# Reordering the last turn of an expert FFN and its final combine, with filler products between

## The edit

The last `turn` now stands ahead of the `down` of the group before, with `g1T` in two buffers. The products of `combine` go round three pairs of banks where there were two. The copies of pairs are shared: even ones on VectorE, odd ones on ScalarE. `gather_pair` runs two pairs ahead and stands behind `combine`. In three places PE computes products of the identity into a bank that nobody reads (3, 4 and 2 of them). The stores are in finer batches. `pair_y` and the scaled second images (`out_part`) move to other buffers.

```diff
-STORE_CUT = (0, 4, 8, 12, 14, 16)
+STORE_CUT = (0, 2, 4, 6, 8, 10, 12, 14, 15, 16)
+DEEP = 3
...
-        g1T = carve(128, 1, FT, 128)
+        g1T = carve(128, 2, FT, 128)
...
-        fin_ps = [(bank(6)[0:TOK, 0:D], bank(0)[0:TOK, 0:D]), (bank(7)[0:TOK, 0:D], bank(1)[0:TOK, 0:D])]
+        fin_ps = [[bank(n)[0:TOK, 0:D] for n in pair] for pair in ((6, 0), (7, 1), (4, 5))]
+        warm_ps = bank(0)[:, 0:128]
...
+            def keep_going(n):
+                for _ in range(n):
+                    nc.tensor.matmul(warm_ps, ident, ident, start=True, stop=True)
+
-            for q in range(MG + 1):
+            for q in range(MG):
                 if q:
                     turn(q - 1)
-                if q < MG:
-                    up(q)
+                up(q)
                 if q >= 2:
                     turn_back(q - 2)
+                if q == MG - 1:
+                    turn(q)
                 if q:
                     down(q - 1)
+            turn_back(MG - 2)
+            down(MG - 1)
+            keep_going(3)
             turn_back(MG - 1)
-
+            keep_going(4)
             pe.wait_ge(yT_taken, MG)
...
             def combine(p):
-                pe.wait_ge(pair_taken, p + 1)
-                if p >= 2:
-                    pe.wait_ge(out_done, p - 1)
-                    pe.wait_ge(out_scaled, p - 1)
+                pe.wait_ge(pair_taken[p % 2], p // 2 + 1)
+                if p >= DEEP:
+                    pe.wait_ge(out_done, p - DEEP + 1)
+                    pe.wait_ge(out_scaled, p - DEEP + 1)
                 for b in range(2):
                     rows = slice(SLOTS * b, SLOTS * b + SLOTS)
-                    last = nc.tensor.matmul(fin_ps[p % 2][b], combT[rows, p, :], pair_y[rows, p % 4, :], start=True, stop=True)
+                    last = nc.tensor.matmul(fin_ps[p % DEEP][b], combT[rows, p, :], pair_y[rows, p % 4, :], start=True, stop=True)
                 last.then_inc(fin_done, 1)
 
             gather_pair(0)
+            gather_pair(1)
+            keep_going(2)
             for p in range(HB):
-                if p + 1 < HB:
-                    gather_pair(p + 1)
                 combine(p)
+                if p + 2 < HB:
+                    gather_pair(p + 2)
...
             for p in range(HB):
-                ve.wait_ge(pair_done, p + 1)
-                if p >= 4:
-                    ve.wait_ge(fin_done, p - 3)
-                nc.vector.tensor_copy(pair_y[:, p % 4, :], pair_ps[p % 2]).then_inc(pair_taken, 1)
+                if p % 2 == 0:
+                    ve.wait_ge(pair_done, p + 1)
+                    if p >= 4:
+                        ve.wait_ge(fin_done, p - 3)
+                    nc.vector.tensor_copy(pair_y[:, p % 4, :], pair_ps[0]).then_inc(pair_taken[0], 1)
                 if p:
                     add_first(p - 1)
             add_first(HB - 1)
...
+            for p in range(HB):
+                if p % 2:
+                    ac.wait_ge(pair_done, p + 1)
+                    if p >= 4:
+                        ac.wait_ge(fin_done, p - 3)
+                    nc.scalar.activation(pair_y[:, p % 4, :], pair_ps[1], ACT.Copy).then_inc(pair_taken[1], 1)
+                if p:
+                    scale_second(p - 1)
+            scale_second(HB - 1)
```

More of the change, by code:

```diff
@@ L199, in fusion_program @@
         g1 = carve(128, 1, FF)
-        g1T = carve(128, 1, FT, 128)
+        g1T = carve(128, 2, FT, 128)
         y2 = carve(128, 2, D)
-        pair_y = carve(2 * SLOTS, 4, D)
+        pair_y = g1.rearrange("p a (r d) -> p (a r) d", d=D)
+        out_part = g1T[0:TOK, 0].rearrange("p j n -> p (j n)").rearrange("p (r d) -> p r d", d=D)
         psum = ctx.enter_context(nc.psum_tensor("psum", [128, 8 * 512], f32))
@@ L268, in fusion_program @@
         fc1_done, gelu_done, h1T_done, h1T_taken, fc2_done, y2_done = (sem(n) for n in ("fc1_done", "gelu_done", "h1T_done", "h1T_taken", "fc2_done", "y2_done"))
-        yT_done, yT_taken, pair_done, pair_taken = sem("yT_done"), sem("yT_taken"), sem("pair_done"), sem("pair_taken")
+        yT_done, yT_taken, pair_done = sem("yT_done"), sem("yT_taken"), sem("pair_done")
+        pair_taken = [sem("pair_taken0"), sem("pair_taken1")]
         fin_done, out_done, stored = sem("fin_done"), sem("out_done"), sem("stored")
@@ L654, in down @@
                             w = down_w[chunk_of["down", 2 * q + i // 2] % RING]
-                            last = nc.tensor.matmul(y2_ps[32 * i:32 * i + 32, :], g1T[:, 0, j, 32 * i:32 * i + 32], w[:, i % 2, j, :],
+                            last = nc.tensor.matmul(y2_ps[32 * i:32 * i + 32, :], g1T[:, q % 2, j, 32 * i:32 * i + 32], w[:, i % 2, j, :],
                                                     start=False, stop=(j == FT - 1), tile_position=(0, 32 * i), skip_group_check=True)
@@ L685, in gather_pair @@
                 if p >= 2:
-                    pe.wait_ge(pair_taken, p - 1)
+                    pe.wait_ge(pair_taken[p % 2], p // 2)
                 for j in range(2):
@@ L876, in add_first, with take_turned, take_slots @@
                 ve.wait_ge(fin_done, p + 1)
-                nc.vector.scalar_tensor_tensor(h[:, 2 * p, :], fin_ps[p % 2][0], rsum2[:, 2 * p:2 * p + 1], h[:, 2 * p, :], ALU.mult, ALU.add).then_inc(out_done, 1)
-            for q in range(MG):
+                nc.vector.scalar_tensor_tensor(h[:, 2 * p, :], fin_ps[p % DEEP][0], rsum2[:, 2 * p:2 * p + 1], h[:, 2 * p, :], ALU.mult, ALU.add).then_inc(out_done, 1)
+            def take_turned(q):
                 ve.wait_ge(h1T_done, q + 1)
-                if q:
-                    ve.wait_ge(fc2_done, q)
-                else:
+                if q >= 2:
+                    ve.wait_ge(fc2_done, q - 1)
+                if q == 0:
                     ve.wait_ge(s["y_done"], NG)
-                nc.vector.tensor_copy(g1T[:, 0].rearrange("p a b -> p (a b)"), h1T_ps).then_inc(h1T_taken, 1)
+                nc.vector.tensor_copy(g1T[:, q % 2].rearrange("p a b -> p (a b)"), h1T_ps).then_inc(h1T_taken, 1)
+            def take_slots(q):
                 ve.wait_ge(fc2_done, q + 1)
@@ L889, in _ @@
                 nc.vector.tensor_copy(y2[:, q % 2, :], y2_ps).then_inc(y2_done, 1)
-            for p in range(HB):
-                ve.wait_ge(pair_done, p + 1)
-                if p >= 4:
-                    ve.wait_ge(fin_done, p - 3)
-                nc.vector.tensor_copy(pair_y[:, p % 4, :], pair_ps[p % 2]).then_inc(pair_taken, 1)
+            for q in range(MG - 1):
+                take_turned(q)
+                if q < MG - 2:
+                    take_slots(q)
+            take_turned(MG - 1)
+            take_slots(MG - 2)
+            take_slots(MG - 1)
+            for p in range(HB):
+                if p % 2 == 0:
[3 more added lines that the diff above has]
+                    nc.vector.tensor_copy(pair_y[:, p % 4, :], pair_ps[0]).then_inc(pair_taken[0], 1)
                 if p:
@@ L1068, in _, with scale_second @@
             ac.wait_ge(rsum2_done, 1)
-            for p in range(HB):
+            def scale_second(p):
                 ac.wait_ge(fin_done, p + 1)
@@ L1073, in _ @@
                 n = 2 * p + 1
-                nc.scalar.activation(g1T[0:TOK, 0].rearrange("p a b -> p (a b)")[:, D * (p % 4):D * (p % 4) + D], fin_ps[p % 2][1], ACT.Copy,
-                                     scale=rsum2[:, n:n + 1]).then_inc(out_scaled, 1)
+                nc.scalar.activation(out_part[:, p % 4, :], fin_ps[p % DEEP][1], ACT.Copy, scale=rsum2[:, n:n + 1]).then_inc(out_scaled, 1)
+            for p in range(HB):
[7 more added lines that the diff above has]
+            scale_second(HB - 1)
         @block.gpsimd
@@ L1265, in _ @@
                 n = 2 * g + 1
-                nc.gpsimd.tensor_tensor(h[:, n, :], g1T[0:TOK, 0].rearrange("p a b -> p (a b)")[:, D * (g % 4):D * (g % 4) + D], h[:, n, :], ALU.add).then_inc(out_added, 1)
+                nc.gpsimd.tensor_tensor(h[:, n, :], out_part[:, g % 4, :], h[:, n, :], ALU.add).then_inc(out_added, 1)
 _OUT = (B, TOK, D)
```

## What the kernel has to compute

```python
dispatch_w = softmax(logits, axis=-1)
combine_w = softmax(logits, axis=-2)
y = einsum('btd,bst->bsd', xn, dispatch_w)
y = einsum('sio,bsi->bso', fc1_weight, y) + fc1_bias
y = gelu(y, approximate=False)
y = einsum('sio,bsi->bso', fc2_weight, y) + fc2_bias
out = einsum('bsd,bst->btd', y, combine_w)      # then h = h + out
```

## Baseline

| | before |
|---|---|
| median of 3 runs | 492.09 us (491.23 to 493.43) |
| profiled execution, its own time | 492.17 us |
| its span | 490.4 us |
| TensorE busy | 425.1 us (87%) |
| granted TensorE clock, last 2 of 40 slices | 5 and 5 tenths |
| granted TensorE clock, the 5 slices ahead of them, in order | 9, 9, 8, 9 and 9 tenths |
| a 128x128 product's instruction (L418), x540, busy | 65.0 us |
| stores of 4 pairs, issue to landing | 4.1 us |

### Its profile

The page is one execution under the profiler, slowest core; times in us unless marked ns, Lnnn a source line. Parts: engine busy times, 40 slices in busy tenths (PEclk is TensorE's granted clock), DMA queues, the critical chain, the costliest instruction groups (busy, mean ns, idle before and its releaser), DMA issues.

```text
span 490.4 us, 9404 instructions
## 1 busy us (share of the span) xinstructions
PE 425.1 (87%) x3634; PEld 300.8 (61%) x3634; DVE 242.7 (49%) x517; ACT 159.3 (32%) x470; POOL 153.5 (31%) x304
## 2 busy tenths in 40 slices
PE   6998897997899599999999988899988776777895
PEld 3446564876585399999999975355444443344552
DVE  0187996899982458776867751021121111111253
ACT  1176103063013337666676663212211111112122
POOL 0047775677750235454544440000000000000042
PEclk9999998899999579999999995999998999989955
DMA  8962044720024698000002040599999999999234
GB/s 271 367 222 67 1 162 141 249 99 2 3 98 132 225 424 363 1 3 1 2 1 98 2 170 26 204 420 425 419 421 420 422 424 421 422 421 422 88 106 121
DMA packets 27231, 101.58 MB, mean 207 GB/s; under 512 B 4527, under 2 KB 15793, under 8 KB 18353
## 3 DMA queue, kind: packets, MB, share of 16 engines
q1 hardware_dynamic: 25457, 100.81, 52.8%
q0 software_dynamic: 1728, 0.16, 0.7%
HBM read 92.25 MB, written 8.70 MB: 206 GB/s over the span
## 4 chain that ended last, share of the span: by engine, by line
PE 63%; DVE 13%; DMA 13%; ACT 4%; issue 3%; SPq 2%; POOL 1%; POOLq 0%; DVEq 0%; ACTq 0%
DMA arena<-weights 12%; DVE arena L754 8%; PE psum L514 6%; PE psum L632 6%; PE psum L436 5%; PE psum L524 5%; PE psum L655 4%; PE psum L611 4%; PE psum L418 4%; PE psum L444 4%; PE psum L406 3%; DVE psum L751 3%; PE psum L535 3%; PE psum L698 3%; PE psum L563 3%
## 5 line engine op out<-in xcount | busy, mean ns | idle before, releaser
L418 PE MATMUL psum<-arena 128*128 128x128 f32 x540 | 65.0, 281 | 13.4 <-DVE arena L754 9.8
L418 PEld LDWEIGHTS psum<-arena 128*128 128x128 f32 x540 | 62.2, 151 | 18.4 <-DVE arena L754 11.9
L754 DVE TENSOR_TENSOR arena<-arena,psum 128x2304 f32<-128x2304 f32 x27 | 68.9, 2553 | 7.5 <-PE psum L418 6.7
L1266 POOL TENSOR_TENSOR arena<-arena 113x192 f32<-113x192 f32 x16 | 9.4, 588 | 183.1 <-ACT arena L1074 183.1
L889 DVE COPY arena<-psum 128x192 f32<-128x192 f32 x16 | 5.7, 358 | 121.1 <-PE psum L655 121.1
L611 PE MATMUL psum<-arena 128*32 128x384 f32 (+1 forms) x384 | 37.3, 458 | 20.5 <-issue 18.8
L1062 ACT ACTIVATE arena<-psum 128x768 f32<-128x768 f32 x16 | 13.0, 811 | 121.9 <-PE psum L632 121.8
L632 PE MATMUL psum<-arena 128*32 128x384 f32 x512 | 51.2, 517 | 0.0
L655 PE MATMUL psum<-arena 128*32 128x192 f32 x768 | 35.6, 327 | 6.0 <-DMA arena<-weights 6.0
L655 PEld LDWEIGHTS psum<-arena 128*32 128x32 f32 x768 | 27.2, 110 | 12.7 <-issue 8.4
L632 PEld LDWEIGHTS psum<-arena 128*32 128x32 f32 x512 | 19.3, 116 | 25.4 <-issue 25.4
(11 more groups left out here) (156 smaller groups left out, 745.5 us busy)
## 6 DMA issues: line engine op xcount, KB each, us to landing
arena<-weights SPq DMA_DIRECT2D x64, 1152.0 KB, 24.4
far_d<-arena SPq DMA_DIRECT2D x3, 1152.0 KB, 8.4
arena<-far_d SPq DMA_DIRECT2D x3, 1152.0 KB, 5.1
arena<-x_halo SPq DMA_DIRECT2D x2, 1296.0 KB, 11.4
arena<-x_cols SPq DMA_DIRECT2D x2, 1152.0 KB, 7.4
off_d<-arena SPq DMA_DIRECT2D x3, 768.0 KB, 4.6
out<-arena SPq DMA_DIRECT2D x3, 672.0 KB, 4.1
arena<-txt SPq DMA_DIRECT2D x1, 1848.0 KB
```

The lines of the kernel that those rows point to most:

```text
L418: last = nc.tensor.matmul(acc[:, 128 * n:128 * n + 128], piece(c, wt, slice(128 * half, 128 * half + 128)), ident, is_transpose=True, star ...
L754: nc.vector.tensor_tensor(pixels(prod_v[:, n % PRODS]), window(ck, i, j), bcast_c(tap_w), ALU.mult).then_inc(prod_v_done, 1)
```

## Forecast, written ahead of the run

TensorE was taken to bound the last 37 us, at half clock in the combine. Combine 8.4 us plus turn 0.4 us, less 0.6 us for fillers and second gather, gave 8.2 us: 484.2 us, range 482.6 to 491.9.

## Timing with the edit

New time over old: 0.9848, so faster.

The changed kernel takes 484.44 us (median of 4 runs, 483.2 to 484.93); the kernel before took 491.66 us beside it (4 runs, 490.04 to 493.43). The ratio is 0.9848, with a 95% interval of 0.9821 to 0.9875, or 7.2 us less. The profiled execution took 483.2 us, its span is 481.4 us and its mean granted clock 0.950, against 0.928 before.

The account below looks back on a forecast made before the run.

Parts of the forecast that it names:

- the combine is bound by TensorE at half clock: Combine, last 37 us: a pair costs 1.43 us, 0.83 us at full clock; over some 14 pairs 8.4 us go away.
- the stretch in which TensorE was busy 0.97 of 2.00 us: Just ahead of the combine: the clock falls behind this thin stretch; fillers there should let it survive into the combine.
- Its other reading: Elsewhere in the profile before: with TensorE busy 3.21 of 5.00 us, it kept its clock.
- VectorE, ScalarE and GpSimd fit under 0.83 us: Combine: their shares of a pair, about 0.6 us each for VectorE and ScalarE, 0.59 us for GpSimd, fit.
- a gain of 0.4 us for the turn moved forward: Last turn: hides the 0.97 us copy but delays the fc2 of the group before about 0.5 us; net 0.4 us.
- 0.4 us for the fillers: Gaps ahead of the combine: 18 filler instructions of 0.12 us overrun their gaps by about 0.4 us.
- 0.2 us for a second gather ahead: Ahead of the combine: gathering a second pair in advance adds 0.2 us.
- the stores have room: End of the kernel: stores must move faster but have room; the tail behind the last pair stays.
- Its doubt: Combine: work that did not raise the half clock may not hold a full one; only part of the gain, or nothing.

## Review

### Why the prediction was right

The main cause of the gain is the filler products, which carry TensorE's clock across the thin stretch ahead of the combine. The kernel before with these products alone took 483.91 us, and without them 491.39 us beside it; the whole change takes 484.44 us. With the fillers taken out of the changed kernel the time was 490.36 us.

- The prediction said that the combine is bound by TensorE at half clock, 1.43 us a pair, and would cost 0.83 us at full clock, 8.4 us less. Right: after the change a pair costs 0.83 us, and from the first product to the end of the 15th of the 16 pairs it is 12.14 us where it was 20.32 us, 8.18 us less.
- It said that the clock falls because of the stretch in which TensorE was busy 0.97 of 2.00 us. Right: with the fillers taken out that stretch was 0.92 of 2.00 us and the clock fell to 0.50; with four products in it, it was 1.57 of 2.00 us and the clock stayed at 1.00. The longest single idle time in the stretch before was 0.68 us, so it is not one long pause. The trace of before shows it, with the transposes of the first two pairs (L688) behind it:

  ```profile
  462.70 0.55 PE L688 MATMUL psum<-arena 96*128 96x96 f32 x4 [0.68 <-ACT arena L1051]
  ```

  Its other reading, that TensorE kept its clock around the start of the last fc1, where it was busy 3.21 of 5.00 us, was true of that trace and is no rule: with the fillers put into the kernel before, the clock was at 0.51 in the 1 us behind a like pause of 1.89 us ahead of the last fc1.

  The Trainium skill, TensorE: Matmul & The Clock Gate, section "What's actually happening", says that the throttled clock is the default and that activity releases it. The traces agree in part: put into the combine at half clock, a burst of twelve products of the identity raised the clock about 4 us in, but the combine's own work, with TensorE busy for 15.00 of 15.00 us, did not. The same page of the Trainium skill, section "Why this matters for your kernels", advises to avoid idle gaps of some microseconds between bursts; by that advice the pauses here were too short to matter, and the measurement says otherwise.
- It said that VectorE, ScalarE and GpSimd fit under 0.83 us. Right, and more than it used: the old combine with all copies on VectorE also ran at 0.83 us a pair, with VectorE busy 8.19 of 10.00 us. The third pair of banks and the shared copies bring nothing measurable.
- It counted a gain of 0.4 us for the turn moved forward. It was 0.23 us: with the turn put back, the last fc2 ended 13.44 us after the start of the last fc1, against 13.21 us. The fc2 starts earlier but takes longer (4.02 us with its bias products, against 3.80 us with the turn put back). A wait for the last chunk of weights would look like that, but the trace records no such wait, and it stays open.
- It charged 0.4 us for the fillers and 0.2 us for a second gather ahead. The fillers cost 0.43 us, all of it from five of the nine: with the four behind the last turn back alone, the stretch from fc2 to first product took 2.39 us, against 2.81 us with nine and 2.38 us before. The 0.2 us was a misreading of the code: the kernel before, too, gathers two pairs ahead of the first product (the four transposes in the row above), and TensorE gets its work in the same order in both. With all fillers taken out of the changed kernel the stretch was again 2.38 us.
- It said that the stores have room. Right: from the end of the 15th pair to the end of the span it was 6.44 us, and 6.38 us in a trace with the old batches.
- Its doubt was that products which did not raise the clock might not hold it. The ground was right and the fear was not: in the changed kernel without fillers, TensorE busy for 15.00 of 15.00 us at half clock did not raise it, and with the fillers the same work at full clock held it to the end.

By the trace the changed stretches sum to 8.18 + 0.27 - 0.43 + 0.10 = 8.1 us, where 0.27 us is the fc2 against before (13.48 less 13.21) and 0.10 us the end (6.54 less 6.44). The prediction's sum was 8.2 us, the medians differ by 7.2 us, and 484.2 us was forecast. That this lies 0.2 us from the measured 484.44 us is luck in part: the start of the last fc1, ahead of the change, scatters over 4 us between traces. Luck has a share in the clock as well, for the kernel before took about 484 us by itself in 2 of 24 runs.

### What to carry to other kernels

Where TensorE is busy all the time, read the granted clock beside the busy share: here 100% busy hid a stage that ran 8 us longer than it had to. Look for a thin stretch ahead of the stage, not within it, and fill a pause in it with products that nobody reads. Four in the longest pause (0.68 us) did as much here as nine in three pauses, at no cost; four in another pause were not tried. Before building more banks or sharing copies, check that the engine with the longest chain would still set the pace at the faster clock.

### What the runs showed of the hardware

- The granted clock depends on what went before. The same combine, with TensorE busy without a break, ran at 0.50 for 15 us and more once the clock had fallen, and at 1.00 for all its 12.14 us where the fillers had held it. In one run, a burst of twelve 128x128 products of the identity in its midst moved the clock from 0.50 to 1.00 in about 4 us, and it stayed there for the 7.9 us left.
- Pauses need not be long to lose it: no pause in the stretch ahead was over 0.68 us. Nor does a longer one always lose it: ahead of the last fc1, seven traces kept 1.00 through pauses of 1.79 to 2.57 us, and one went to 0.50 behind a pause of 1.89 us. Which of the two comes, these runs do not explain.
- The same kernel can keep its clock in one run and lose it in the next. The kernel before took 483.5 and 484.4 us in 2 of 24 runs, with a mean clock of 0.947 as after the change, and 1 of 10 runs without fillers took 486.11 us, with 0.946. These runs left no trace, so that the clock held in their combine is inferred from the mean. Of the 17 runs of kernels with fillers in the gaps, 16 lay between 482.32 and 484.93 us; the other (486.36 us) held its clock too and was late ahead of the change.
